# Two narrow attention stages: value products split over successive units, pass one ahead of pass two, a third block of exponentials, and a rearranged prologue

**Profile.** The page is one execution under the profiler, slowest core; times in us unless marked ns, Lnnn a source line. Parts: engine busy times, 40 slices in busy tenths (PEclk is TensorE's granted clock), DMA queues, the critical chain, the costliest instruction groups (busy, mean ns, idle before and its releaser), DMA issues. The chain is left out here.

```text
span 2088.0 us, 28792 instructions
## 1 busy us (share of the span) xinstructions
PE 1837.1 (88%) x10240; PEld 781.6 (37%) x10330; DVE 1325.4 (63%) x1713; ACT 961.4 (46%) x1385; POOL 762.5 (37%) x890
## 2 busy tenths in 40 slices
PE   7999999999686898898788697999986888599998
PEld 4444444444251222222255354444451222344443
DVE  4666666656357888888356934555646886356554
ACT  2555555545344677777523232332333777223332
POOL 1566665666603011111000403555531111155554
PEclk9999999999987999999877787999996999799999
DMA  5000000000107111111000001010113111011101
GB/s 227 1 21 22 11 22 18 14 22 11 31 24 255 50 56 50 50 59 48 26 0 0 0 0 32 31 36 30 35 41 124 55 54 38 25 33 33 33 30 35
DMA packets 71428, 87.99 MB, mean 42 GB/s; under 512 B 24368, under 2 KB 46648, under 8 KB 71056
## 3 DMA queue, kind: packets, MB, share of 16 engines
q1 hardware_dynamic: 71312, 86.46, 13.2%
HBM read 64.93 MB, written 20.98 MB: 41 GB/s over the span
## 5 line engine op out<-in xcount | busy, mean ns | idle before, releaser
L1082 DVE TENSOR_REDUCE mx_n<-ps 128x2 f32<-128x1024 f32 x384 | 454.8, 1220 | 89.5 <-PE ps L985 86.4
L1069 ACT ACTIVATE pbuf<-ps 128x1024 f32<-128x1024 f32 x384 | 376.4, 1025 | 172.7 <-PE ps L997 172.3
L1581 POOL TENSOR_TENSOR arena<-arena 128x512 bf16<-128x512 f32 x256 | 289.8, 1133 | 262.0 <-DVE arena L1536 262.0
L670 POOL TENSOR_TENSOR pbuf<-pbuf 128x512 bf16<-128x512 f32 x256 | 277.7, 1090 | 193.9 <-ACT pbuf L516 192.5
L1496 ACT ACTIVATE arena<-ps 128x512 f32<-128x512 f32 x256 | 152.9, 597 | 377.3 <-PE ps L1456 366.1
L1536 DVE TENSOR_TENSOR arena<-arena,ps 128x512 f32<-128x512 f32 x256 | 175.4, 685 | 203.1 <-PE ps L1456 167.0
L1456 PE MATMUL ps<-arena,moe 128*128 128x512 bf16 (+1 forms) x752 | 285.7, 380 | 1.0
L548 DVE TENSOR_REDUCE mx<-ps 128x1 f32<-128x512 f32 x256 | 176.1, 690 | 149.3 <-PE ps L390 144.0
L1013 PE MATMUL ps<-pbuf,arena 128*32 128x256 f32 x3072 | 244.7, 395 | 21.4 <-ACT sq L1059 19.2
L516 ACT ACTIVATE pbuf<-ps 128x512 f32<-128x512 f32 x256 | 152.9, 597 | 172.8 <-PE ps L442 171.7
L1454 PE MATMUL ps<-arena,moe 128*128 128x512 bf16 x504 | 196.2, 389 | 20.3 <-DVE arena L1524 15.3
(11 more groups left out here) (242 smaller groups left out, 2634.2 us busy)
## 6 DMA issues: line engine op xcount, KB each, us to landing
arena<-e_w SPq DMA_DIRECT2D x64, 256.0 KB, 3.1
arena<-n_q SPq DMA_DIRECT2D x96, 96.0 KB
arena<-n_k SPq DMA_DIRECT2D x96, 96.0 KB
std<-a_rec SPq DMA_DIRECT2D x32, 256.0 KB, 3.8
moe<-moe_w SPq DMA_DIRECT2D x1, 6144.0 KB, 25.6
std<-n_rec SPq DMA_DIRECT2D x24, 256.0 KB
n_q<-arena SPq DMA_DIRECT2D x10, 384.0 KB, 3.2
n_k<-arena SPq DMA_DIRECT2D x10, 384.0 KB, 3.3
```

Source lines behind the costliest of these rows:

```text
L670: nc.gpsimd.tensor_tensor(p_low[:, u % 4, :], pbuf[:, u % 4, :], parts(pbuf[:, u % 4, :])[:, :, 1], ALU.subtract).then_inc(sem("a_rest"), 1)
L1069: nc.scalar.activation(pbuf[:, at:at + 2, :], self.slot("a", n), ACT.Exp, scale=D8 ** -0.5) \
L1082: nc.vector.reduce_max(mx_n[:, g % 2, at:at + 2], self.slot("d", n), AX.X).then_inc(self.s("max"), 1)
L1581: nc.gpsimd.tensor_tensor(hid_rest[n % 4], hid[n % 4], parts(hid[n % 4])[:, :, 1], ALU.subtract) \
```

**Timings so far.**

| what | value |
|---|---|
| time, median of 3 runs | 2090.6 us (2079.6 to 2094.7) |
| the profiled execution: its own time, and the span of the profile | 2089.81 us, 2088.0 us |
| busy shares of the span: PE, PEld, DVE, ACT, POOL | 88%, 37%, 63%, 46%, 37% |
| row maxima (line 1082, VectorE) | 384, 454.8 us busy, mean 1220 ns; 89.5 us idle before them, 86.4 of it for pass one (line 985) |
| exponentials (line 1069, ScalarE) | 384, 376.4 us busy, mean 1025 ns; 172.7 us idle before them, 172.3 of it for pass two (line 997) |
| value products (line 1013, TensorE) | 3072 records, 244.7 us busy |

**Reference program.**

```python
def _L0_attn_b_ref(x, ...):              # 16 heads, two softmaxes each
    Q = (x @ Wq).reshape(B, S, NUM_HEADS, 2 * HEAD_DIM).transpose(0, 2, 1, 3)
    K = (x @ Wk).reshape(B, S, NUM_HEADS, 2 * HEAD_DIM).transpose(0, 2, 1, 3)
    V = (x @ Wv).reshape(B, S, NUM_HEADS, HEAD_DIM).transpose(0, 2, 1, 3)
    Q1, Q2 = jnp.split(Q, 2, axis=-1)
    K1, K2 = jnp.split(K, 2, axis=-1)
    A1 = jnp.einsum('bhqd,bhkd->bhqk', Q1, K1) * scaling
    A2 = jnp.einsum('bhqd,bhkd->bhqk', Q2, K2) * scaling
    attn = jax.nn.softmax(A1, axis=-1) - lamb * jax.nn.softmax(A2, axis=-1)
    out = jnp.einsum('bhqk,bhkd->bhqd', attn, V)
    out = out.transpose(0, 2, 1, 3).reshape(B, S, DIM) @ Wo
    ...                                  # layer norm

def _L1_attn_b_ref(x, ...):              # 16 heads, masked keys
    q, k, v = ...                        # x @ w.T + b, split into 16 heads of 8
    scores = jnp.einsum('bthd,bshd->bhts', q, k) * scale
    scores = jnp.where(key_mask, scores, -jnp.inf)
    attn = jax.nn.softmax(scores, axis=-1)
    out = jnp.einsum('bhts,bshd->bthd', attn, v).reshape(B, T, C)
    return out @ wo_w.T + wo_b
```

**Change tried.** In each unit, pass one of the unit 16 ahead now comes before pass two, and the ring of slots is filled in that order. The value product of a pair of units is cut in two, and each half goes to a unit of its own, where before both stood in the odd units. The exponentials get a third block of buffer, which overlays operands of the projections. The output projection is cut in two halves, in units 4 and 6. In the prologue, all but the last eight projections come before the first pass one, the last eight go between the second eight passes one, GpSimd makes the first shift earlier, and half of the stores move behind the first loads, one per group. Cut to its core:

```diff
+        p_more = arena[:, 9216:11264].rearrange("p (s t) -> p s t", s=HH)
...
                 for n in range(self.units):
-                    self.fills.append(("a", n))
                     if n + 2 * PAIRS < self.units:
                         self.fills.append(("d", n + 2 * PAIRS))
+                    self.fills.append(("a", n))
...
+            def home(self, idx):
+                return (idx + 16 - self.np) % 12
+
+            def weights(self, g, i):
+                r = (TPC * g + i) % 3
+                return pbuf[:, HH * r:HH * (r + 1), :] if r < 2 else p_more
...
             def sp(self, sp):
-                if self.tensors == 2:
-                    for idx in range(0, 4):
-                        self.store(sp, idx)
-                    self.load(sp, 0)
-                    self.load(sp, 1)
-                    for idx in range(4, 8):
-                        self.store(sp, idx)
-                    self.load(sp, 2)
-                    for idx in range(8, 10):
-                        self.store(sp, idx)
-                    self.drop_shift(sp, 0)
-                    for idx in range(10, 12):
-                        self.store(sp, idx)
-                    self.place_shift(sp, 0)
-                    for idx in range(12, 16):
-                        self.store(sp, idx)
-                else:
-                    for idx in range(0, 2):
-                        self.store(sp, idx)
-                    self.load(sp, 0)
-                    self.load(sp, 1)
-                    for idx in range(2, 6):
-                        self.store(sp, idx)
-                    self.drop_shift(sp, 0)
-                    for idx in range(6, 8):
-                        self.store(sp, idx)
-                    self.place_shift(sp, 0)
-                    self.load(sp, 2)
+                late = self.np // 2
+                for idx in range(0, 2):
+                    self.store(sp, idx)
+                self.load(sp, 0)
+                if self.tensors == 2:
+                    for idx in range(2, 4):
+                        self.store(sp, idx)
+                self.load(sp, 1)
+                for idx in range(2 * self.tensors, 3 * self.tensors):
+                    self.store(sp, idx)
+                self.drop_shift(sp, 0)
+                for idx in range(3 * self.tensors, late):
+                    self.store(sp, idx)
+                self.place_shift(sp, 0)
+                self.load(sp, 2)
...
                 for g in range(self.ng):
...
+                    if g < self.np - late:
+                        self.store(sp, late + g)
...
             def pe(self, pe):
-                early = 2 * (2 * self.tensors + 1)
+                early = len(jobs) - PAIRS
                 self.proj_pe(pe, jobs[:early])
                 for n in range(2 * PAIRS):
                     pass1(n)
-                    self.proj_pe(pe, jobs[early + n:early + n + 1])
+                    if n >= PAIRS:
+                        self.proj_pe(pe, [jobs[early + n - PAIRS]])
                 for g in range(self.ng):
                     for t in range(PAIRS):
                         n = PAIRS * g + t
+                        if n + 2 * PAIRS < self.units:
+                            pass1(n + 2 * PAIRS)
                         pass2(n)
-                        for half in range(2):
-                            if t == 1 and g >= 1:
-                                values(g - 1, TPC - 1, half)
-                            if t in (3, 5, 7):
-                                values(g, (t - 3) // 2, half)
-                            if half == 0 and n + 2 * PAIRS < self.units:
-                                pass1(n + 2 * PAIRS)
-                        if t == 6 and g >= 3 and g % 2 == 1:
-                            project((g - 3) // 2)
+                        if n >= 3:
+                            k = (n - 3) // 2
+                            values(k // TPC, k % TPC, (n - 3) % 2)
+                        if t in (4, 6) and g >= 3 and g % 2 == 1:
+                            project((g - 3) // 2, (t - 4) // 2)
...
             def act(self, act):
+                        if n == 4 and not self.masked:
+                            act.wait_ge(self.put(4), 96)
+                            act.wait_ge(self.put(6), 96)
-                        if p == 0 and TPC * g + i >= 2:
-                            act.wait_ge(self.s("av"), self.at("av", TPC * g + i - 1))
+                        if p == 0 and TPC * g + i >= 3:
+                            act.wait_ge(self.s("av"), self.at("av", TPC * g + i - 2))
...
             def pool(self, pool):
-                for idx in range(self.np):
-                    ...
-                operands(0)
-                operands(1)
-                negate(0)
+                for kind, k, _, _ in jobs[:len(jobs) - PAIRS]:
+                    if kind == "tile":
+                        low(k)
+                operands(0)
+                negate(0)
+                for kind, k, _, _ in jobs[len(jobs) - PAIRS:]:
+                    if kind == "tile":
+                        low(k)
+                operands(1)
                 negate(1)
```

More of the change, by code:

```diff
@@ L790, in middle @@
                     act.wait_ge(self.s("rest"), self.at("rest", idx + 1))
-                    nc.scalar.activation(n_parts[idx % 12][:, 1, :], n_rest[idx % 3], ACT.Copy) \
+                    nc.scalar.activation(n_parts[self.home(idx)][:, 1, :], n_rest[idx % 3], ACT.Copy) \
                         .then_inc(self.s("mid"), 1)
@@ L800, in proj_act @@
                     bias = v(self.bias[self.tile(idx)[1]])
-                    nc.scalar.activation(n_parts[idx % 12][:, 0, :], ps[:, bank, :], ACT.Identity, bias=bias) \
+                    nc.scalar.activation(n_parts[self.home(idx)][:, 0, :], ps[:, bank, :], ACT.Identity, bias=bias) \
                         .then_inc(self.s("hi"), 1)
@@ L827, in proj_dve @@
                         nc.vector.scalar_tensor_tensor(n_rest[k % 3], ps[:, bank, :], v(self.bias[side]),
-                                                       n_parts[k % 12][:, 0, :], ALU.add, ALU.subtract) \
+                                                       n_parts[self.home(k)][:, 0, :], ALU.add, ALU.subtract) \
                             .then_inc(self.s("rest"), 1)
@@ L858, in store @@
                     sp.wait_ge(self.s(ready), self.at(ready, idx + 1))
-                    src = n_parts[idx % 12][:, part, :]
+                    src = n_parts[self.home(idx)][:, part, :]
                     count = len(range(*at.indices(6)))
@@ L1004, in values @@
                     pe.wait_ge(self.s("exp"), self.at("exp", PAIRS * g + 2 * i + 2))
-                    if i == 0:
+                    if i == 0 and half == 0:
                         pe.wait_ge(self.s("vst"), self.at("vst", g + 1))
@@ L1013, in values @@
                         last = nc.tensor.matmul(n_o[32 * h:32 * h + 32, q], vn[g % 4][:, i, h, :],
-                                                pbuf[:, HH * (i % 2) + h, q], start=(i == 0 and g % 2 == 0 and half == 0),
+                                                self.weights(g, i)[:, h, q], start=(i == 0 and g % 2 == 0 and half == 0),
                                                 stop=(i == TPC - 1 and g % 2 == 1 and half == 1))
@@ L1017, in values, with project @@
                         last.then_inc(self.s("av"), 1)
-                def project(q):
+                def project(q, half):
                     per = self.gpb // 2
                     b, at = q // per, q % per
+                    cols = slice(half * T // 2, (half + 1) * T // 2)
                     pe.wait_ge(self.s("norm"), self.at("norm", q + 1))
@@ L1026, in project @@
                         pe.wait_ge(self.s("add"), self.at("add", b))
-                    nc.tensor.matmul(n_x, w(f"{self.n}_wo", at * P, P), onorm[:, 0, :], start=(at == 0),
-                                     stop=(at == per - 1)).then_inc(self.s("pr"), 1)
+                    last = nc.tensor.matmul(n_x[:, cols], w(f"{self.n}_wo", at * P, P), onorm[:, 0, cols],
+                                            start=(at == 0 and half == 0), stop=(at == per - 1 and half == 1))
+                    if half == 1:
+                        last.then_inc(self.s("pr"), 1)
                 ln_pe(pe, self.ln, x)
                 jobs = self.jobs()
-                early = 2 * (2 * self.tensors + 1)
+                early = len(jobs) - PAIRS
                 self.proj_pe(pe, jobs[:early])
@@ L1039, in pe @@
                         n = PAIRS * g + t
+                        if n + 2 * PAIRS < self.units:
+                            pass1(n + 2 * PAIRS)
                         pass2(n)
-                        for half in range(2):
-                            if t == 1 and g >= 1:
-                                values(g - 1, TPC - 1, half)
-                            if t in (3, 5, 7):
-                                values(g, (t - 3) // 2, half)
```

(37 more changed lines are left out.)

**After the run.** The edit hardly moved the run time (+0.42%).

The changed kernel takes 2095.7 us (median of 20 runs, 2080.1 to 2102.1) against 2086.3 us for the kernel before (20 runs): ratio 1.0042, 95% interval 1.0022 to 1.0062, so it is some 9 us slower. Ten more runs on another occasion gave 2088.1 against 2086.9 us, ratio 1.0015 (0.9983 to 1.0047), which alone shows no difference; the changed kernel drew a higher mean clock there (0.940 against 0.938). The profiled execution took 2101.4 us, its span is 2099.6 us.

A forecast was written before the change was run, and what follows sets the result against it. It took the order of TensorE and three score slots to pace steady units at 1.30 us; 0 to 10 us more there and about 12 us less in the prologues gave about 10 us less: 2080 us, range 2060 to 2097.

The forecast's parts named there:

- 12 us off the prologues: Prologues of stages b and c: some 8 us from b, most of a 4.07 us load wait from c.
- about 2 us back for the loop: Steady attention loop: estimated 0 to 10 us more over 352 units; the sum came to about 10 us less.
- the order of a unit gains nothing: Steady narrow attention: the change leaves the pacing loop alone, so 1.30 us a unit again.
- insertions into the loop: Steady units: projection halves before pass one, less room for transposes and reciprocal; 0 to 10 us more, copy-out stall included.
- strongest way to a slower kernel: Projection halves and VectorE's small operations cost 0.08 us a unit, 28 against 12 us: 2106 us; slower by over 1%: 0.12.
- The copy-out stalls less: Steady loop: the stall at ScalarE's copy-out of value products gets shorter; no separate size given.
- the shorter store queue: Stage b prologue: eight stores instead of twelve ahead of the shift rows; part of some 8 us.
- an earlier transpose: Stage b prologue: transpose comes earlier, so pass two, at 667.48 after the shift rows, starts sooner; part of some 8 us.
- a load that was to go: Stage c prologue: 4.07 us lost to a load at 1601.79, most of which should go.

**Why the prediction was wrong about the direction.**

**The main cause.** The forecast took 12 us off the prologues, gave about 2 us back for the loop and ended at 10 us less, 2080 us, counted from a median of three runs (2090.6 us) where twenty gave 2086.3 us. Measured at equal clock (all runs read at a mean granted clock of 0.938), the kernel became 6.5 us slower, 2093.5 against 2087.0 us. The prologues became 7.5 to 7.8 us shorter, but the loop behind them grew by 10 to 13 us, in two parts.

About 6.1 us of that are there wherever the new loop is: with the prologue alone undone, the loops of stages b and c and their ends take 318.2 + 135.8 + 15.5 + 15.5 us, against 315.0 + 134.5 + 14.7 + 14.7 us in the kernel before. Most of it is the split of the output projection. With the projection in one piece again and all else changed, a stretch of 16 units from one copy-out of value products to the next takes 22.58 us instead of 22.78, and the ends of the two stages 14.9 us instead of 15.3 to 15.7. Over 20 such stretches and the ends that makes about 5 us, an estimate from these rows; at equal clock that kernel takes 2087.2 us.

The other 4 to 7 us come with the stores that were moved into the first groups: there 16 units take 23.6 to 25.4 us in the changed kernel, and 22.78 us where the stores are back in the prologue. With the loop alone undone (the old order of a unit and of the slots, value halves in the odd units, projection whole) the kernel took 2081.6 us, with the prologue alone undone 2097.0 us, against 2095.7 us for the whole change.

The time still lies within the forecast's 2060 to 2097 us. That is the width of the range: the misses of 4 to 7 us each, named below, all lie on the slow side.

**Right: the order of a unit gains nothing.** The forecast said that pass two, half a value product, pass one and row maximum make a loop of 1.30 us a unit before and after. The changed kernel's pass twos start 2.61 us apart for two units, where they were 2.60 us apart. With half a value product put ahead of pass two, undisturbed units took 1.20 us: it is this product, now in each unit, that keeps the loop at 1.30 us.

**Right in kind, summed too low: insertions into the loop.** The forecast allowed 0 to 10 us for projection halves and VectorE's small operations, and then set only about 2 us into the sum. They took 6.1 us, far from the 28 us that the forecast named as its strongest way to a slower kernel. Each half projection keeps pass one back by 0.63 us, 1.26 us in 16 units; the whole one of 512 columns takes 1.06 us, from 870.42 to 871.48 us in the trace of the kernel with the projection whole. The difference of 0.20 us is that of the stretches, 22.78 against 22.58 us. The addition of a batch, which did not lengthen a stretch in the kernel before, now costs about 0.3 us in each of five. The copy-out stalls less, as forecast: in most stretches the value product waits 0.57 us for it instead of 0.88 us (a row of the kernel before, then one of the changed kernel).

```profile
901.05 0.64 PE L1013 MATMUL ps<-pbuf,arena 128*32 128x256 f32 x8 [0.88 <-ACT sq L1059]
...
911.48 0.64 PE L1011 MATMUL ps<-arena 128*32 128x256 f32 x8 [0.57 <-ACT sq L1061]
```

**The step that failed: the moved stores were counted only where they left.** The forecast credited the prologue with the shorter store queue and gave the stores no price where they went. They cost 4.1 us in one profile of the changed kernel and 6.7 us in the other, summed as the first three stretches of b and the first of c over the length of the later ones. In these groups a store is issued ahead of the small gather of the softmax sums. The gather comes late, VectorE's reciprocal waits for it (in stage b 0.9 us at the longest in one profile, 1.40 us in the other, and not at all in the same groups of the kernel before), and the row maximum, which is in the loop, stands behind the reciprocal: in the latter profile it started only at 702.49 us, though its pass one had started at 700.29. The Trainium skill, TensorE: Matmul & The Clock Gate, says in its section on the architecture of the array: "ACT/DVE are strict FIFO"; the trace agrees here, since the reciprocal of 0.35 us that waited 1.40 us was followed by the row maximum, which did not pass it.

These waits are found in the same four groups of every kernel with the moved stores, and in none with the stores in the prologue. They add up to 3.7 and 4.1 us in the two profiles of the changed kernel, and to 2.7 us with the old loop, where the stores cost 2.6 us. In the second profile of the changed kernel and in that of the kernel with the projection whole, the granted clock also fell in these stretches (to 0.55 from 706 to 709 us in the former), and the stores cost 6.7 and 6.8 us. Whether the gather is late because it is issued after the store, or because both share the DMA engines, no run separates.

**The prologue was over-sized.** About 12 us were forecast, 7.5 to 7.8 us were measured: 5.6 us in stage b instead of 8, and 1.9 to 2.2 us in stage c instead of 4. In stage b the forecast saw the first pass two held by the shift, and counted on an earlier transpose. The transpose did come 9.6 us earlier after the first projection (29.65 us instead of 39.26), but the first pass two only 4.4 us (42.20 us instead of 46.61): it does not wait for the shift any more, but stands in TensorE's order behind seventeen passes one and all projections. These are rows of the changed kernel's timeline:

```profile
655.75 2.08 PE L783 MATMUL ps<-xn,wsb 128*128 128x512 f32 x2
...
657.87 0.69 ACT L810 ACTIVATE parts_out<-ps,vsb 128x512 bf16<-128x512 f32 x1 [11.95 <-PE ps L783]
...
658.45 0.62 ACT L800 ACTIVATE parts_out<-std 128x512 bf16<-128x512 f32 x1
...
659.15 1.15 POOL L1179 TENSOR_TENSOR parts_out<-std,parts_out 128x512 bf16<-128x512 f32 x1 [11.98 <-ACT parts_out L800]
...
661.23 0.21 DVE L1093 STREAM_TRANSPOSE turned<-shift_n 128x32 bf16<-128x32 bf16 x1 [2.77 <-POOL shift_n L1168]
...
673.78 0.38 PE L995 MATMUL ps<-arena 58*128 58x512 bf16 x2
```

ScalarE makes the middle part of the last early projection (658.45) only after the high part of the first late one (657.87). GpSimd's shift stands behind that, and VectorE loses 2.77 us at the transpose, nearly the 3.17 us of before. TensorE stands idle for 0.5 to 2.1 us ahead of most of the first eight passes one, and from 650 to 660 us it is granted 0.50 of its clock, the lower of its two levels (1.2 of 2.4 GHz); there a projection takes 2.08 us (655.75), and 1.10 us at 670.47 us. What each of these costs was not tested. In stage c the wait for a load that was to go fell from 4.07 to 0.76 us, but the first pass one of c now waits 13.0 us for its load instead of 10.9, so that all waits for these loads fell by only 1.2 us (the kernel before, then the changed one; total us, times, longest):

```profile
PE ps L985 <- DMA arena<-n_mask: 15.0, 2, 10.9
...
PE ps L983 <- DMA arena<-n_mask: 13.8, 2, 13.0
```

**What stays open.** The length of the two stages in a profile, from first projection to last copy-out, and the time at equal clock can be compared kernel by kernel (us against the kernel before):

| kernel | two stages | time at equal clock |
|---|---|---|
| changed, two profiles | +2.2 and +5.4 | +6.5 |
| value product ahead of pass two | -9.9 | -10.7 |
| loop undone | -5.4 | -4.9 |
| prologue undone | +7.9 | +7.4 |
| projection halves between the passes | +1.9 | +3.6 |
| projection whole | +0.4 | +0.2 |

For the changed kernel a further 1 to 4 us can't be placed. That undoing the split gains 6.4 us rests on the equal-clock reading and the rows: by the medians of their common occasion that kernel and the changed one do not differ (2088.8 and 2088.1 us), at mean clocks of 0.938 and 0.940; a line through the runs of that occasion alone leaves 5.3 us between them (standard error 1.1). The granted clock of the rest of the kernel varies between executions of the same kernel; no run shows why.

**What to carry to other kernels.**

Write down the loop that paces the steady part, step by step with start times, and look whether a reordering takes a step out of it; spreading a step over all units leaves the pace where it was. What was inserted on that loop here was paid at each insertion, so one whole piece (1.06 us) was cheaper than two halves (1.26 us). When transfers are moved out of a prologue, price them where they go: look which small transfer stands behind them in the queue, and which in-order engine waits for that.

**What was not expected of the hardware.**

Two executions of the same changed kernel left 1443 us (span 2099.6 us) and 1426 us (span 2085.5 us) for everything outside the two stages, each counted from its layer norm to its last copy-out, at mean granted clocks of 0.934 and 0.940. That spread is larger than the effect that was looked for, while late stretches of 16 units without an add repeat to 0.02 us within these two profiles.
